# A four-batch decoder layer on one core: the selective scan is prepared in halves, and two of its sixteen steps are put beside the output projection

### What is the reference?

```
x = x + attention(layernorm(x))                      # 16 heads, 4 key heads, causal, low-rank q and kv, output projection w_o
x = x + mamba(ctx_1024, z=layernorm(x))              # reads x after attention only in its gate
x = x + mlp(layernorm(x))                            # 512 -> 2048 -> 512, weights rounded to mxfp4

# mamba, d_inner 512, 16 states:
x = silu(conv4(in_proj @ ctx) + conv_b)              # [512, 512 positions]
dt_low, Bm, Cm = split(x_proj @ x)
dt = softplus(dt_proj @ dt_low + dt_proj_b)
for n in range(16):  state_n = scan(state * exp(dt * A_n) + dt * x * Bm_n);  y += state_n * Cm_n
y = (y + D * x) * silu(z)
```

### What does the change do?

The preparation of a batch's scan is cut in two halves of the channels and moved to the start of the tail, ahead of most of the output projection. Its buffers change: the convolution works in `du`, its tanh and `u` in `probsT`, the softplus in `ring1` and `ring0`. The absolute value and the maximum of the softplus go from VectorE to ScalarE (Abs and Relu as PSUM is read). The output projection is written to the two TR banks, one tile at a time, and not to SC; the attention compression comes after `dt_proj`. Step 0 of the next batch's scan runs in slots 43 and 44 of the tail, step 1 at the head of the next turn, and the other fourteen are spread over slots -2 to 33. The gate is multiplied with `y` first (`take_y`, in the front) and with the tanh later (slot 1); the tanh reads `xs` with scales worked out by two small GpSimd products. The stream of the gated scan back into `xs` moves from slots 0 and 1 to 3 and 4 on VectorE (2 and 3 on TensorE).

```diff
+EARLY = 2
-STEP_AT = {STEP_FIRST + j * (STEP_LAST - STEP_FIRST) // (2 * NS - 1): divmod(j, 2) for j in range(2 * NS)}
-HALVES = [UNITS + k for k in (5, 6, 7, 9, 11, 13, 14, 15)]
-WO_TILES = ((0, 1), (2,), (3,))
+STEP_AT = {STEP_FIRST + j * (STEP_LAST - STEP_FIRST) // (2 * (NS - EARLY) - 1): divmod(2 * EARLY + j, 2) for j in range(2 * (NS - EARLY))}
+HALVES = [UNITS + k for k in (3, 5, 9, 10, 11, 12, 13, 14)]
+ADD_AT = [UNITS + k for k in (5, 10, 13, 15)]
...
-            tanh_c, u = dA[0], dA[1]
-            expx, onep, logp = ring0, ring1, dA[0]
+            conv = du
+            u = probsT[:, :, :, :].rearrange("p k b q -> p (k b q)").rearrange("p (m l) -> p m l", m=NI)
+            expx, onep, logp = ring1[:, :, :], by_rows(ring[1]), ring0[:, :, :]
...
-                        ("in", 0, (in_evac, 1, 1)), ("in", 1, (in_evac, 2, 1)), ("wo", 0, (x1_ready, 1, 0)),
-                        ("xp", 0, (bc_read, 1, 1)), ("wo", 1, (x1_ready, 2, 0)), ("dt", 0, (dt_evac, 1, 1)),
-                        ("wo", 2, (x1_ready, 3, 0)), ("dt", 1, (dt_evac, 2, 1))]
+            sc_uses += [("inp", 0, (inp_evac, 1, 1)), ("inp", 1, (inp_evac, 2, 1)), ("xp", 0, (bc_read, 1, 1)),
+                        ("dt", 0, (dt_evac, 1, 1)), ("dt", 1, (dt_evac, 2, 1)),
+                        ("in", 0, (in_evac, 1, 1)), ("in", 1, (in_evac, 2, 1))]
...
+            tr_uses += [("wt", t, (x1_ready, t + 1, 0)) for t in range(3)]
+            tr_uses += [("ct", c, (ct_evac, c + 1, 1)) for c in range(2)] + [("wt", 3, (x1_ready, 4, 0))]
...
                 def next_batch(i, n, b):                      # TensorE
...
-                    if n in (UNITS + 3, UNITS + 4):
-                        compress(i, b, n - UNITS - 3)
-                    if n == UNITS + 8:
+                    if n == UNITS + 4:
                         x_proj(i, b)
-                    if n in (UNITS + 10, UNITS + 12):
-                        dt_proj(i, b, (n - UNITS - 10) // 2)
+                    if n == UNITS + 6:
+                        dt_proj(i, b, 0)
+                        dt_proj(i, b, 1)
+                    if n == UNITS + 7:
+                        spread_b(b, 0)
+                    if n in (UNITS + 7, UNITS + 8):
+                        compress(i, b, n - UNITS - 7)
+                    if n in (UNITS + 13, UNITS + 14):
+                        if n == UNITS + 14:
+                            spread_c(b, 0)
+                        compressed_turned(i, b, n - UNITS - 13)
+                    if n == UNITS + 15:
+                        spread_b(b, 1)
...
+                def widths(i, b, k):                          # ScalarE
+                    if in_turn(i) and k == 0:
+                        act.wait_ge(*summed(i, 16 * (NS - 1)))
+                    act.wait_ge(*dt_done(b, k + 1))
+                    for e in range(2):
+                        m = 2 * k + e
+                        last = nc.scalar.activation(expx[:, m, :], sc_slot("dt", k)[:, e, :], ACT.Abs, bias=dtb[:, m:m + 1])
+                    last.then_inc(absx_ready.sem, 1)
+                    act.wait_ge(*absx_ready(b, k + 1))
+                    nc.scalar.activation(expx[:, 2 * k:2 * k + 2, :], expx[:, 2 * k:2 * k + 2, :], ACT.Exp, scale=-1.0)\
+                        .then_inc(expx_ready.sem, 1)
+                    for e in range(2):
+                        m = 2 * k + e
+                        last = nc.scalar.activation(dt[:, m, :], sc_slot("dt", k)[:, e, :], ACT.Relu, bias=dtb[:, m:m + 1])
+                    last.then_inc(dt_evac.sem, 1)
+                def logarithm(i, b, k):
+                    if in_turn(i) and k == 0:
+                        act.wait_ge(*summed(i, 16 * NS))
...
                 def next_batch(i, n, b):                      # VectorE
+                    if n == UNITS + 2:
+                        convolution(b, 0)
                     if n == UNITS + 3:
-                        convolution(i, b)
-                    if n == UNITS + 5:
-                        silu(i, b)
+                        convolution(b, 1)
+                        silu(b, 0)
+                        silu(b, 1)
+                    if n == UNITS + 4:
+                        split_bc(i, b)
                     if n == UNITS + 6:
+                        softplus_max(b)
+                    if n == UNITS + 8:
                         compressed_norm(i, b)
-                    if n == UNITS + 8:
-                        split_bc(i, b)
+                    if n == UNITS + 9:
+                        softplus_sum(b)
+                    if n == UNITS + 11:
+                        turned_keys(i, b)
+                        feed(b, 0)
                     if n == UNITS + 12:
-                        softplus_arg(i, b)
-                    if n == UNITS + 13:
-                        softplus_log(b)
-                    if n == UNITS + 15:
-                        softplus_sum(b)
+                        scan(b, 0)
...
                         if n == FIRST:                        # VectorE
                             if not first:
                                 dve.wait_ge(*comp_ready(i, 1))
-                                row_moments(i - 1, z_stats, z_var, z_eps)
-                            step_widths(i)
+                                row_moments(i - 1, zst, z_stats, z_var, z_eps)
+                            feed(i, 1)
+                            scan(i, 1)
                         if n == FIRST + 1:
                             rotate(i, 0)
+                            if not first:
+                                take_y(i)
+                        if n in (3, 4) and not first:
+                            add_scan(i, (2 * n - 6, 2 * n - 5))
...
-                        if n == FIRST + 2 and not first:
+                        if n == 1 and not first:
                             gate(i)
-                        if n == FIRST + 3:
-                            second_zeros(i)
-                        if n in (0, 1) and not first:
-                            add_scan(i, (2 * n, 2 * n + 1))
...
-                        if n in (UNITS + 9, UNITS + 12, LAST):
-                            add_attention(i, (n - UNITS - 9) // 3, last_turn)
+                        if n in ADD_AT:
+                            add_attention(i, ADD_AT.index(n), last_turn)
```

More of the change, by code:

```diff
@@ L404, in sc_slot, with wo_bank @@
                 return SC[:, 2 * (sc_place[kind, n] % 2):2 * (sc_place[kind, n] % 2) + 2, :]
-            def wo_slot(k, last_turn):
-                return SC[:, 2 * (k % 2):2 * (k % 2) + 2, :] if last_turn else sc_slot("wo", k)
+            def wo_bank(t, last_turn):
+                return TR[:, t % 2, :] if last_turn else tr_bank("wt", t)
             def free(eng, i, uses, at):
-                sig, count, turns = uses[at][2]
-                eng.wait_ge(*sig(i, count, turns if at >= 0 else turns - 1))
+                last = max(k for k in range(len(uses)) if k % 2 == at % 2)
+                sig, count, turns = uses[at - 2 if at >= 2 else last][2]
+                eng.wait_ge(*sig(i, count, turns if at >= 2 else turns - 1))
             def sc_free(eng, i, kind, n):
-                free(eng, i, sc_uses, sc_place[kind, n] - 2)
+                free(eng, i, sc_uses, sc_place[kind, n])
             def unit(n):
@@ L427, in blocks @@
                 return [b[k:k + 4] for k in range(0, len(b), 4)]
-            tr_uses = [("ct", c, (ct_evac, c + 1, 0)) for c in range(3)]
-            tr_uses += [("yt", t, (yt_read, t + 1, -1)) for t in range(NT)]
+            tr_uses = [("ct", 2, (ct_evac, 3, 0))]
             pt_first = []
@@ L446, in tr_free @@
             def tr_free(eng, i, kind, n):
-                at = tr_place[kind, n]
-                free(eng, i, tr_uses, at - 2 if at >= 2 else max(k for k in range(len(tr_uses)) if k % 2 == at) - len(tr_uses))
+                free(eng, i, tr_uses, tr_place[kind, n])
             block = outer.enter_context(nc.Block())
@@ L616, in stream_out @@
                         pe.wait_ge(*gated(i - 1, 1))
+                        pe.wait_ge(*y_taken(i - 1, 1))
                     for t in tiles:
                         if alone and t < 2:
-                            pe.wait_ge(*inv_copied(i - 1, TWOS))
+                            pe.wait_ge(*x1_ready(i - 1, NT))
+                        elif alone:
+                            pe.wait_ge(*yt_read(i - 1, 1 + max(k for k in range(t) if (tr_place["yt", k] - tr_place["yt", t]) % 2 == 0)))
                         else:
@@ L686, in half_tile, with compressed_turned, spread_b, spread_c @@
                     t, half = h // 2, h % 2
-                    k = next(k for k, tiles in enumerate(WO_TILES) if t in tiles)
-                    at = WO_TILES[k].index(t)
-                    if at + half == 0:
+                    if half == 0:
                         if not last_turn:
-                            sc_free(pe, i, "wo", k)
-                        elif k < 2:
```

(109 more changed lines are left out.)

223 lines of the change are left out of this document (109 added, 114 removed).

### Where does the old version spend its time?

One profiled execution on the slowest core, in us unless ns is written; L12 is line 12 of the kernel. 1 busy time (PEld: TensorE's weight loads), 2 busy tenths in 40 slices (PEclk: granted clock), 3 DMA queues, 4 the chain that ended last, 5 costly groups with the idle time before them and its releaser, 6 DMA issues. The chain is left out here.

```text
span 1327.8 us, 16178 instructions
## 1 busy us (share of the span) xinstructions
PE 1045.8 (79%) x5469; PEld 574.1 (43%) x5490; DVE 1006.4 (76%) x1006; ACT 746.5 (56%) x1495; POOL 472.7 (36%) x187
## 2 busy tenths in 40 slices
PE   6469887986889799588878967888942278999997
PEld 3135454533445454344555424555421133444443
DVE  2599898567989866798996679889898699544344
ACT  3478686437768754677776267778302143444442
POOL 0035454302555530165454004555565235101010
PEclk9679998997899899889989997999985589999999
DMA  9025554400855460075545206555700510202020
GB/s 305 1 47 109 106 120 94 113 0 16 191 104 103 96 143 2 8 167 105 114 88 127 76 8 147 116 111 104 195 20 32 192 41 0 96 1 95 0 95 32
DMA packets 35241, 116.86 MB, mean 88 GB/s; under 512 B 6352, under 2 KB 7120, under 8 KB 25952
## 3 DMA queue, kind: packets, MB, share of 16 engines
q0 software_dynamic: 9216, 67.11, 25.4%
q1 hardware_dynamic: 25952, 48.80, 10.9%
HBM read 36.21 MB, written 8.39 MB: 34 GB/s over the span
## 5 line engine op out<-in xcount | busy, mean ns | idle before, releaser
L1317 POOL TENSOR_TENSOR ring<-ring,c_sb 128x2048 f32<-128x2048 f32 x44 | 199.5, 4534 | 288.8 <-DVE ring L1097 262.3
L564 PE MATMUL SC<-k_sb,queries 128*128 128x512 f32 (+3 forms) x512 | 189.5, 481 | 25.5 <-ACT queries L806 15.9
L1097 DVE TENSOR_TENSOR_SCAN ring<-dA,ring 128x2048 f32<-128x2048 f32 x44 | 197.1, 4480 | 2.5 <-ACT dA L842 2.5
L842 ACT ACTIVATE dA<-dt,A 128x511 f32<-128x511 f32 x256 | 170.5, 722 | 5.4 <-DVE dA L1178 5.3
L830 ACT ACTIVATE probs<-SC,nmax 128x128 f32<-128x128 f32 (+3 forms) x256 | 132.6, 527 | 42.9 <-DVE nmax L1065 42.7
L604 PE MATMUL AV<-probsT,v_sb 128*64 128x128 f32 x1280 | 103.1, 292 | 60.9 <-DVE heads_out L1079 60.2
L806 ACT ACTIVATE probsT<-TR 128x512 f32<-128x512 f32 (+1 forms) x192 | 100.9, 528 | 70.1 <-PE TR L579 68.6
L1065 DVE TENSOR_REDUCE nmax<-SC 128x2 f32<-128x256 f32 (+3 forms) x128 | 104.3, 815 | 38.2 <-PE SC L566 38.0
L1521 DVE SCALAR_TENSOR_TENSOR hlo<-hid,hscale,hhi 128x512 f16<-128x512 f32 x64 | 68.6, 1080 | 83.8 <-ACT hhi L1580 83.7
L564 PEld LDWEIGHTS SC<-k_sb,queries 128*128 128x128 f32 x512 | 88.6, 208 | 76.1 <-issue 45.4
L579 PE MATMUL TR<-ident,probs 128*128 128x128 f32 x640 | 110.6, 289 | 10.8 <-DVE xs L1049 6.7
(11 more groups left out here) (195 smaller groups left out, 1915.9 us busy)
## 6 DMA issues: line engine op xcount, KB each, us to landing
y<-ring POOLq DMA_DIRECT2D x44, 1024.0 KB, 7.0
y<-padded POOLq DMA_DIRECT2D x20, 1024.0 KB, 7.3
xn<-in_x SPq DMA_DIRECT2D x5, 1024.0 KB, 5.1
zn<-x_scratch SPq DMA_DIRECT2D x5, 1024.0 KB, 7.7
xs<-in_x SPq DMA_DIRECT2D x4, 1024.0 KB, 10.9
queries<-rot SPq DMA_DIRECT2D x64, 64.0 KB, 2.0
x_scratch<-xs SPq DMA_DIRECT2D x4, 1024.0 KB, 5.0
chunk<-in_w_blocks SPq DMA_DIRECT2D x4, 1024.0 KB, 10.0
```

The lines of the kernel that those rows point to most:

```text
L564: mm(o[:, e, 0:keys], q_sb[:, g % 2, 2 * a + e, qt * P:(qt + 1) * P], k_sb[:, g, 0:keys], start=True, stop=False)
L842: last = nc.scalar.activation(dA[s % 2][:, m, 1:S], dt[:, m, 1:S], ACT.Exp, scale=A[:, m, s:s + 1])
L1097: V.tensor_tensor_scan(r, dA[s % 2][:, :, :].rearrange("p m l -> p (m l)"), r, 0.0, ALU.mult, ALU.add)\
L1317: G.tensor_tensor(by_rows(ring[s % 3]), by_rows(ring[s % 3]), c_sb[:, s % 2, :].unsqueeze(1).broadcast_to([P, NI, S]), ALU.mult).then_inc( ...
```

### How fast was the old version?

| what | value |
|---|---|
| median of three runs | 1333.43 us (1331.33 to 1336.28) |
| the profiled execution | 1329.63 us, its span 1327.8 us |
| PE busy | 1045.8 us, 79% |
| DVE busy | 1006.4 us, 76% |
| ACT busy | 746.5 us, 56% |
| POOL busy | 472.7 us, 36% |
| mean granted TensorE clock | 0.914 |

### Did it help?

Slower: a run takes 5.9% more time than it did.

The changed kernel takes 1412.28 us (median, 1410.01 to 1414.23), the kernel before 1333.36 us (1331.33 to 1336.28), four executions each. The ratio is 1.059, with a 95% interval of 1.0564 to 1.0615: slower by 79 us, where 42 us less were forecast.

What follows compares the result with a forecast made beforehand. VectorE was taken to bound the attention stretch and TensorE the tail; 1333 us less 36 us in the attention stretches and 6 us at the joins gave 1291 us, range 1266 to 1320 us.

Steps and rivals of the forecast that it cites:

- VectorE sets the pace of the attention stretch, and two steps less give 9 us in each of four turns, 36 us.: Attention stretch: two scan steps less, minus a gate part, free 11.2 us of VectorE; 80% shows, 36 us over four turns.
- Step 0 fits in the tail's spare time on VectorE, and tail and front together save 2 us at each of three joins: Tail and front: step 0 uses VectorE's 26.5 us to spare; shorter chain, new waits and step 1 net 6 us saved.
- The prediction's way to end slower: Tail: TensorE stalls behind VectorE's softplus, feed and scan 0, costing 49.5 us against 36 gained, 1347 us; chance of slower 0.06.
- The first preparation only pays for the two steps, nothing: Before the first turn: no output projection hides scan steps, so the shorter chain only pays for them; no gain.
- the last tail and the MLP keep their time: End of the kernel, after the last attention stretch: no change in time.

### Why was the prediction wrong?

The main cause of the 79 us is the pair of scan steps put beside the output projection and at the head of the turn. With the changed kernel's sixteen steps all back in the attention slots, and everything else of the change kept, the time was 1358.82 us against 1412.28 us: 53.5 us of the 79 us. About 26 us belong to the rest of the change, and their cause stays open. Two mechanisms of the early steps were found, a wait for `y` and a GpSimd product beside a scan; undone one at a time they gave 17 to 19 and 9 to 13 us, and what is left of the 53.5 us was not split further.

**VectorE sets the pace of the attention stretch, and two steps less give 9 us in each of four turns, 36 us.** This step failed, and it was 36 of the 42 us forecast. The kernel before with fourteen steps instead of sixteen took 1329.05 us against 1331.80 us, a ratio of 0.9987 (0.9966 to 1.0008): the term is worth about 3 us in all, not 36. The error was to read a pace from a busy share over 156 us. VectorE was busy for 89% of that window and TensorE for 80%. (The window was also cut off its place, with the front in it and the last 22 us of the stretch left out; from the first row maximum to the end of the last scan VectorE was busy 143.6 of 155.4 us, TensorE 129.5, which would have misled in the same way.) Slot by slot the lead changes: in slots 4 to 7 TensorE was busy 15.48 of 15.64 us, while in others both wait for one another through scores, row maximum and exponential. And a step taken out moves the others. With fourteen steps slots 4 to 7 held two scans instead of one and took 19.78 us, 4.1 us more, while slots 8 to 11 held one instead of two and took 2.0 us less, with TensorE busy 13.96 and VectorE 14.74 of their 18.14 us. With eight steps, when VectorE had 54 us less to do in each batch, the time fell by 20.4 us a batch, 2.55 us a step, against the 6.75 us that a step costs VectorE.

**Step 0 fits in the tail's spare time on VectorE, and tail and front together save 2 us at each of three joins** (a join is the tail and the front between two batches)**.** They lost 8.9 us at each, from 83.4 to 92.3 us, and 8.4 us of that are the early steps' doing: with no early steps and the rest of the change kept, the three joins took 84.1, 83.0 and 84.6 us. The reordered tail is itself longer: from the end of the last scan to the first arithmetic on the gate's norm statistics it took 60.1 us before, 64.2 to 65.9 us without early steps and 70.0 us with them. What the reordering lost there the front gave back, as the step widths had left it. VectorE had the time to spare, but not at the right moment.

The prediction's way to end slower, TensorE stalled in the tail behind VectorE's softplus, product with B and scan 0, did not come as worded. TensorE stood 2.94 us before the seventh of the eight halves of the output projection, but for ScalarE's copy of the transposed attention compression (`cqT`), which stood behind the decays of the early steps. With no early steps it stood 0.78 us. The changed kernel, then the one without early steps:

```profile
833.87 5.40 PE L709 MATMUL TR<-wo_sb,heads_out 128*128 128x512 f32 x8 [2.94 <-ACT cqT L834]
```

```profile
790.39 3.70 PE L709 MATMUL TR<-wo_sb,heads_out 128*128 128x512 f32 x8 [0.78 <-ACT cqT L827]
```

**What the prediction did not see: who may write y.** The early step needs the accumulator `y`, which belongs to the batch before until its gate has been multiplied, and that needs the whole output projection and its norm. So in the changed kernel batch 2's sum of step 0 was issued at 607.77 us, 30 us after its scan had ended, and for 15.04 us of that GpSimd stood idle. With three ring buffers the wait reached VectorE as 6.62 us in slot 0. With the gate reading another table and `y` filled already in the tail, the time was 1393.56 us, 19 us less. A dependency of this sort stands in no row of the trace before, since there the sum was never early; it had to be read from the code.

**What it did not see either: a GpSimd product beside a scan.** In GpSimd's fixed order the product of step 0 stood behind the powers of the gate's norm, and so started 0.4 us before VectorE's scan of step 1. That scan took 8.39 us; the other engine's product lay beside 4.1 us of it. Moving this one product ahead of the powers brought the scan to 4.43 us and the kernel to 1399.38 us, 13 us less (9 us with each set against the kernel before as timed beside it). The Trainium skill, "SBUF — State Buffer", section "Who interferes with whom", says that a VectorE instruction with two SBUF inputs and a GpSimd instruction that reads SBUF use one exclusive port pair, held for the whole instruction. By that rule the scan would stand for the product's remaining 4.1 us and then take its 4.4, by estimate 8.5 us; the trace agrees with 8.39. The two repairs were each measured alone and may not add up. The effect was there to be read before the change: a scan at the head of the kernel before took 6.20 us with 1.9 us of a GpSimd product beside it.

**The first preparation only pays for the two steps, nothing; the last tail and the MLP keep their time.** The chain to the step widths did get shorter, from 71.34 to 63.98 us, but the first row maximum came 7.0 us later, at 91.9 us: the steps cost more than the shorter chain gave, and the scan of step 1 took 6.7 us there. The last part grew by 2.9 us.

**The remaining 26 us.** With no early steps and the gate back in the front as well, the kernel still took 1357.01 us, so the move of the gate is not the cause. What is left is the halved preparation and the output projection in the transposes' banks, with the new buffers and the gate's new arithmetic. Of the 27 us between the spans of this kernel and the kernel before, some 14 us lie in the attention stretches, 8 us in the joins and 5 us behind the last scan. The traces show one thing that goes with it: TensorE's granted clock is lower. It was busy 1045.8 us before (5469 matmuls on record) and 1068.0 us in this kernel (5490), at a mean clock of 0.914 and 0.898. In the tail a place can be pointed at: the first half tile of the output projection now waits 2.44 us for ScalarE's copies, which stand behind a tanh, and its eight matmuls then take 6.78 us where eight such took 3.60 us a little later. Here is that place in this kernel:

```profile
742.56 0.66 PE L658 MATMUL TR<-ident,xn 128*128 128x128 f32 x4 [0.21 <-ACT queries L826]
745.66 6.78 PE L708 MATMUL TR<-wo_sb,heads_out 128*128 128x512 f32 x8 [2.44 <-ACT queries L826]
752.27 3.60 PE L681 MATMUL SC<-probsT,xp_sb 128*112 128x512 f32 x8
755.71 3.60 PE L708 MATMUL TR<-wo_sb,heads_out 128*128 128x512 f32 x8
```

Whether such stalls cause the 26 us, the larger part of which lies in the attention stretches, was not tried: the halves, the banks and the copies' order were not undone one by one, and the cause stays open.

### What carries over to other kernels?

Before work is moved away from an engine because its busy share is the highest, cut the stretch into windows of a few slots: where another engine fills a window, nothing comes back there, and where work that stays is spread anew, see which window gets more of it. The cheapest test is to leave the work out altogether; here it would have shown 3 us where 36 were forecast. And before a step is started early, follow its result as well as its inputs: the buffer that it accumulates into, and the place of its follow-up in another engine's fixed order, decide whether early is early at all.

### What did the runs show of the hardware?

A VectorE scan over 128 x 2048 with both inputs in SBUF makes no headway while a GpSimd product that began before it is running: 8.39 us where 4.1 us of a product lay beside it, 4.43 us after that product had been moved away, and nothing else changed. The profile gives the lost time as the length of the scan, not as a wait, so it is found by the mean of its group (4480 ns before, 4843 ns after) and not in the list of waits.

Both this and its absence for an operand in PSUM can be seen in the kernel before. A GpSimd product, then VectorE's product with B, which reads one operand from PSUM, and a scan:

```profile
563.11 4.56 POOL L1317 TENSOR_TENSOR ring<-ring,c_sb 128x2048 f32<-128x2048 f32 x1 [19.34 <-DVE ring L1097]
```

```profile
563.21 2.28 DVE L1089 TENSOR_TENSOR padded<-du,BC 128x2048 f32<-128x2048 f32 x1
...
566.93 5.02 DVE L1097 TENSOR_TENSOR_SCAN padded<-dA,padded 128x2048 f32<-128x2048 f32 x1
```

The product with B kept its 2.28 us with 4.5 us of the GpSimd product still to run; the scan, with 0.7 us of it left, took 5.02 us, where scans with no GpSimd work beside them took 4.39 to 4.43 us. It goes the other way too: in the changed kernel a GpSimd product of only 128 x 4 elements that began at 739.16 us, 0.6 us into a scan, took 3.81 us and ended with the scan, where such a product took 0.20 us elsewhere.

TensorE's granted clock changed far from the edits. In slots 8 to 11 the same 113 matmuls were granted 1.00, the upper of its two levels of 1.2 and 2.4 GHz throughout, in the kernel before and 0.85 in the changed kernel with no early steps and the gate back in the front, which differ in the tail, the front and the first slots but not in these; the window took 23.1 us instead of 20.1, with TensorE busy 3.2 us longer. What lowered the clock was not found. A comparison of two stretches should look at the clock first.
